# A Quaternion layer interleaved with an FFN: its biases moved from TensorE to VectorE, and its steps rearranged

**Profiler page.** The page is one execution under the profiler, slowest core; times in us unless marked ns, Lnnn a source line. Parts: engine busy times, 40 slices in busy tenths (PEclk is TensorE's granted clock), DMA queues, the critical chain, the costliest instruction groups (busy, mean ns, idle before and its releaser), DMA issues.

```text
span 4159.8 us, 55976 instructions; the slowest of 8 cores (4121.8 to 4159.8 us)
## 1 busy us (share of the span) xinstructions
PE 3883.8 (93%) x18808; PEld 1611.6 (39%) x18808; DVE 1721.3 (41%) x2567; ACT 1735.6 (42%) x1923; POOL 401.0 (10%) x701
## 2 busy tenths in 40 slices
PE   3799999999999879998999989999999999999999
PEld 1333333333333334443444433433333333343434
DVE  4355555555554522222222234453534344454431
ACT  4588888888888711111211212222222121212111
POOL 1100000000000011111111101010000001010111
PEclk8899999999999989999999989999999999999999
DMA  9411212210101157877776744655646464646485
GB/s 226 93 25 38 62 37 67 52 36 32 36 11 36 35 188 224 229 187 201 210 209 195 208 154 142 192 159 163 164 155 182 137 177 147 167 157 157 151 210 155
DMA packets 326467, 562.05 MB, mean 135 GB/s; under 512 B 186672, under 2 KB 186672, under 8 KB 323632
## 3 DMA queue, kind: packets, MB, share of 16 engines
q0 software_dynamic: 88112, 331.93, 28.4%
q1 hardware_dynamic: 238080, 226.54, 20.1%
HBM read 479.22 MB, written 85.98 MB: 136 GB/s over the span
## 4 chain that ended last, share of the span: by engine, by line
PE 51%; DMA 4%; DVE 3%; SPq 3%; ACT 2%; issue 2%; DVEq 0%; ACTq 0%; POOLq 0%
PE psG L1087 16%; PE psU L1087 16%; PE psX L1141 5%; PE psG L1107 5%; PE psU L1107 5%; SPq L739 2%; DMA xb<-x2s 2%; PE psX L1159 1%; PE psX L1144 1%; PE psX L1124 1%; DVE bns L842 1%; DVE bns L843 1%; ACT vals L1044 1%; DMA lnT<-xn 1%; DMA wr<-wgu 1%
## 5 line engine op out<-in xcount | busy, mean ns | idle before, releaser
L435 ACT ACTIVATE PT<-psL,negc 128x1024 bf16<-128x1024 f32 x1024 | 1105.0, 1115 | 175.9 <-PE psL L508 173.4
L1087 PE MATMUL psG<-lnT,wr 128*128 128x512 bf16 x3072 | 742.3, 385 | 66.1 <-DMA lnT<-xn 37.3
L1087 PE MATMUL psU<-lnT,wr 128*128 128x512 bf16 x3072 | 728.1, 380 | 0.0
L1039 ACT ACTIVATE gb<-psG 128x512 bf16<-128x512 f32 x384 | 229.5, 598 | 1153.6 <-PE psU L1087 1153.4
L943 DVE SCALAR_TENSOR_TENSOR hact<-psU,gb 128x512 bf16<-128x512 f32 x384 | 265.6, 692 | 913.9 <-ACT gb L1039 913.9
L508 PE MATMUL psL<-Q_all,K_fm 128*128 128x512 bf16 x2048 | 613.2, 381 | 6.9 <-ACT PT L435 2.6
L523 PE MATMUL psO<-PT,Vt 128*128 128x512 bf16 x2048 | 609.7, 379 | 0.0
L1087 PEld LDWEIGHTS psG<-lnT,wr 128*128 128x128 bf16 x3072 | 300.2, 99 | 442.0 <-issue 98.1
L1087 PEld LDWEIGHTS psU<-lnT,wr 128*128 128x128 bf16 x3072 | 301.7, 98 | 366.5 <-issue 7.2
L1107 PE MATMUL psG<-wr,hact 128*128 128x512 bf16 x1536 | 396.8, 381 | 20.2 <-DVE xr L860 16.7
L1107 PE MATMUL psU<-wr,hact 128*128 128x512 bf16 x1536 | 395.9, 380 | 0.0
(11 more groups left out here) (143 smaller groups left out, 3009.8 us busy)
## 6 DMA issues: line engine op xcount, KB each, us to landing
wr<-wgu POOLq DMA_DIRECT2D x384, 512.0 KB, 4.1
wr<-wd POOLq DMA_DIRECT2D x192, 512.0 KB, 4.3
xa<-x SPq DMA_DIRECT2D x64, 512.0 KB, 5.9
xb<-x2s SPq DMA_DIRECT2D x64, 512.0 KB, 9.2
x1s<-xa SPq DMA_DIRECT2D x32, 512.0 KB, 2.6
xb<-x1s SPq DMA_DIRECT2D x32, 512.0 KB, 9.5
xr<-x1s SPq DMA_DIRECT2D x64, 256.0 KB, 8.3
x2s<-xr SPq DMA_DIRECT2D x64, 256.0 KB, 5.5
```

The source lines that it names most:

```text
L435: E.activation(PT[e % NPT][:, :], psL[e % 2][:, :], AF.Exp, bias=negc[b % 2][:, :], scale=1.0).then_inc(exp_ok, 1)
L1039: E.activation(gb[k % 2][:, :], psG[k % 2][:, :], AF.Silu, bias=0.0, scale=S127).then_inc(silu_ok, 1)
L1087: i = E.matmul(ps[:, :], wr[m % NWR][:, o + c * 128:o + c * 128 + 128], lnT[:, c * 512:(c + 1) * 512], start=(c == 0), stop=(c == 7))
```

**Timings so far.**

| | before |
|---|---|
| device time, median of three (range) | 4184.85 us (4165.52 to 4239.76) |
| profiled execution's own time | 4161.37 us |
| its span on the slowest core | 4159.8 us |
| TensorE matmul (PE) busy | 3883.8 us, 93% |
| VectorE (DVE) busy | 1721.3 us, 41% |
| ScalarE (ACT) busy | 1735.6 us, 42% |
| GpSimd (POOL) busy | 401.0 us, 10% |
| mean granted TensorE clock of that core | 0.975 |

**Computes.**

```python
x = x + attn_a(layernorm(x))
x = x + ffn(layernorm(x))
x = x + attn_b(layernorm(x))
x = x + ffn(layernorm(x))

def ffn(x):                                   # hidden 3072, int weights / 127
    return (silu(x @ wg.T) * (x @ wu.T)) @ wd.T

def attn_b(x):                                # 256 quaternions a row
    keys = unit_norm((x @ Wk.T + bk).reshape(L, 256, 4))
    values = (x @ Wv.T + bv).reshape(L, 256, 4)
    memory = cumsum(quat_mul(values, keys), axis=0)
    r = quat_mul(memory, quat_conj(keys)).reshape(L, 1024) / sqrt(position)
    normed = layernorm(r) * ln_g + ln_b
    return x + (normed @ Wo.T + bo)           # x is the layernormed input here
```

**Patch.**

- The bias matmuls (a row of ones times the bias) go. VectorE adds the biases of keys and values as it evacuates them from psX, which ScalarE did before. The projection's bias, kept on all 128 partitions, joins the normalised input: xt = x * (1 + rstd) + bias, and the mean's term is added with psX.
- Running sums, their evacuation, column sums and retrieval move to earlier chunks (HM = 7 instead of 9, 10 and 13), and a running sum's evacuation to its own chunk instead of the next; ten instead of six of the 28 binding products run ahead of the pass.
- The statistics of the retrieved rows are taken in chunks 20 to 23, and the carry's update comes behind the chunks.
- The first Quaternion block is normalised in pass 5 instead of 6, and in pass 6, as in the others, keys and values come ahead of the second down half.
- The carry enters the running sums by a 128-row matrix with ones in row 0.
- Wo, Wk and Wv are loaded in 24 pieces, spread over the stream of FFN weights, instead of three bursts of four.

```diff
-NB0 = 6
+NB0 = 10
+HM = 7
...
+                def norm_block(p):
+                    return 0 if p == 5 else p - 6 if 7 <= p <= 13 else None
...
                 def sync(E):
...
-                            elif fronts(p):
-                                xload("1", 4 * (p - 6) + i)
+                            elif norm_block(p):
+                                xload("1", 4 * norm_block(p) + i)
...
-                        if p == 6:
+                        if p == 5:
                             for i in range(4):
                                 xload("1", i)
...
                 def gpsimd(E):
...
-                        if m in (60, 80, 100):
-                            for j in range(4):
-                                s = slice(j * 2048, (j + 1) * 2048)
-                                dst, src = {60: (Wgo, dWo), 80: (Wk, dWk), 100: (Wv, dWv)}[m]
-                                E.dma_start(dst[:, s], src[:, s]).then_inc(cw_ok, 16)
+                        if m % 5 == 0 and 40 <= m < 160:
+                            j = (m - 40) // 5
+                            dst, src = ((Wgo, dWo), (Wk, dWk), (Wv, dWv))[j // 8]
+                            c = slice(j % 8 * 1024, j % 8 * 1024 + 1024)
+                            E.dma_start(dst[:, c], src[:, c]).then_inc(cwo_ok if j < 8 else cwk_ok, 16)
...
                 def vector(E):
...
+                    def keyval(t):
+                        b = t // 4
+                        if b and t % 4 == 0:
+                            E.wait_ge(qs, 28 * 2 * b)
+                        for j, (dst, brow) in enumerate(((keys, bkp), (vals, bvp))):
+                            E.wait_ge(kv_ps, 2 * t + j + 1)
+                            E.tensor_tensor(dst[:, t % 4 * 1024:t % 4 * 1024 + 1024], psX[j][:, :], brow[:, :],
+                                            ALU.add).then_inc(kv_ok, 1)
...
                     def rest(t):
...
-                        E.tensor_scalar(xt[:, :], xt[:, :], r1p[:, t:t + 1], nmr["1"][:, t:t + 1],
-                                        ALU.mult, ALU.add).then_inc(ts_ok, 1)
+                        E.scalar_tensor_tensor(xt[:, :], xt[:, :], r1p[:, t:t + 1], bias[:, :],
+                                               ALU.mult, ALU.add).then_inc(ts_ok, 1)
...
-                            i = E.tensor_tensor(xt[:, h], psX[t % 2][:, h], xt[:, h], ALU.add)
+                            i = E.scalar_tensor_tensor(xt[:, h], psX[t % 2][:, h], nmr["1"][:, t:t + 1], xt[:, h],
+                                                       ALU.add, ALU.add)
...
-                                if fronts(p) and 9 <= hc <= 12:
-                                    xstats("1", 4 * (p - 6) + hc - 9)
-                                if hc >= 13:
-                                    for i in range(3 * (hc - 13), min(28, 3 * (hc - 13) + 3)):
+                                if norm_block(p) and HM <= hc < HM + 4:
+                                    xstats("1", 4 * norm_block(p) + hc - HM)
+                                if hc >= HM + 4:
+                                    for i in range(3 * (hc - HM - 4), min(28, 3 * (hc - HM - 4) + 3)):
                                         retrieve(b, i)
-                                if hc == 23:
-                                    carry_on(b)
+                                if hc >= 20:
+                                    if hc == 20:
+                                        E.wait_ge(qs, 28 * (2 * b + 2))
+                                    t = 4 * b + hc - 20
+                                    stats("r", t, bb[:, t % 4 * 1024:t % 4 * 1024 + 1024])
...
+                        if mids(p):
+                            negmean("r", 4 * b, 4, b + 1)
+                        if norm_block(p):
+                            negmean("1", 4 * norm_block(p), 4, norm_block(p) + 1)
+                            ones_plus(norm_block(p))
+                        if mids(p):
+                            carry_on(b)
+                        for i in range(4):
+                            residual(p, 0, i)
...
-                        if p == 6:
+                        if p == 5:
                             for t in range(4):
                                 xstats("1", t)
-                        if mids(p):
-                            E.wait_ge(qs, 28 * (2 * b + 2))
-                            for t in range(4 * b, 4 * b + 4):
-                                stats("r", t, bb[:, t % 4 * 1024:t % 4 * 1024 + 1024])
-                            negmean("r", 4 * b, 4, b + 1)
...
-                        if p == 6:
-                            for i in range(4):
-                                residual(p, 1, i)
                         if fronts(p):
+                            for t in range(4 * (p - 6), 4 * (p - 5)):
+                                keyval(t)
                             norms(p - 6)
                             unit(p - 6)
                             for i in range(NB0):
                                 bound(p - 6, i)
-                        if p != 6:
-                            for i in range(4):
-                                residual(p, 1, i)
+                        for i in range(4):
+                            residual(p, 1, i)
...
                 def scalar(E):
...
-                            if mids(p) and 10 <= hc <= 13:
-                                t = 4 * b + hc - 10
+                            if mids(p) and HM <= hc < HM + 4:
+                                t = 4 * b + hc - HM
                                 E.wait_ge(mem_ps, t + 1)
...
-                            for t in range(4 * f, 4 * f + 4):
-                                for j, dst in enumerate((keys, vals)):
-                                    E.wait_ge(kv_ps, 2 * t + j + 1)
-                                    E.activation(dst[:, t % 4 * 1024:t % 4 * 1024 + 1024], psX[j][:, :],
-                                                 AF.Identity, bias=0.0, scale=1.0).then_inc(kv_ok, 1)
...
                 def tensor(E):
...
                     def project(t):
...
-                            i = E.matmul(ps[:, h], ones_row[:, :], bias[0:1, h], start=False, stop=True,
-                                         skip_group_check=True)
...
                     def keyval(t):
...
-                                i = E.matmul(psX[j][:, h], ones_row[:, :], brow[0:1, h], start=False, stop=True,
-                                             skip_group_check=True)
...
                     def running(t):
...
-                            m = E.matmul(psX[0][:, h], ones_row[:, :], carry_bf[0:1, h], start=False, stop=True,
+                            m = E.matmul(psX[0][:, h], row0[:, :], carry_bf[:, h], start=False, stop=True,
...
-                            if mids(p) and 9 <= hc <= 12:
-                                running(4 * b + hc - 9)
-                            if mids(p) and hc == 13:
+                            if mids(p) and HM <= hc < HM + 4:
+                                running(4 * b + hc - HM)
+                            if mids(p) and hc == HM + 4:
                                 colsum(b)
                         down(p, 0)
...
                         if p == 6:
-                            down(p, 1)
...
-                        if p != 6:
-                            down(p, 1)
+                        down(p, 1)
```

More of the change, by code:

```diff
@@ L83, in build @@
         ones_col = T("ones_col", [128, 1], BF16)
-        ones_row = T("ones_row", [1, 128], BF16)
-        ident = T("ident", [128, 128], BF16)
         triu = T("triu", [128, 128], BF16)
@@ L170, in stage_a @@
                 res_ok = sem("a_res")
-                CONSTS = 8
+                CONSTS = 5
                 def xt_out(t):
@@ L213, in gpsimd @@
                     E.memset(ones_col[:, :], 1.0).then_inc(const_ok, 1)
-                    E.memset(ones_row[:, :], 1.0).then_inc(const_ok, 1)
-                    E.memset(ident[:, :], 1.0).then_inc(const_ok, 1)
                     E.memset(triu[:, :], 0.0).then_inc(const_ok, 1)
-                    E.wait_ge(const_ok, 6)
-                    E.affine_select(out=ident[:, :], in_=ident[:, :], compare_op=ALU.is_equal, fill=0.0,
-                                    base=0, pattern=[[-1, 128]], channel_multiplier=1).then_inc(const_ok, 1)
+                    E.wait_ge(const_ok, 4)
                     E.affine_select(out=triu[:, :], in_=triu[:, :], compare_op=ALU.is_gt, fill=1.0,
@@ L629, in stage_bcd @@
                 r1p = TB("r1p", [128, NT], F32)
[L630 to L634, removed]
+                carry = TB("carry", [128, 1024], F32)
+                carry_bf = TB("carry_bf", [128, 1024], BF16)
+                bkp = TB("bkp", [128, 1024], BF16)
+                bvp = TB("bvp", [128, 1024], BF16)
+                bias = TB("bias", [128, 1024], BF16)
+                row0 = TB("row0", [128, 128], BF16)
                 gcol = TB("gcol", [128, 8], F32)
@@ L649, in stage_bcd @@
```

(95 more changed lines are left out.)

**Outcome.** Change in run time: -4.6%.

The kernel after takes 3973.4 us (median of four runs), 0.954 of the time before, 95% interval 0.951 to 0.957: faster by 4.6%, some 190 us, where 112 us were forecast; the absolute time lies below the range of 4010 to 4100 us. Ratios, and the times and differences of the experiments, leave out executions in which a die ran at a lower clock (they then stand for 3970.72 us after and some 4162 us before; of one experiment a single execution is left, and no comparable trace).

What follows compares the result with a forecast made beforehand. From the seventh FFN pass on, TensorE was taken to bound the kernel. Terms 41 + 46 + 20 + 5 + 10 - 10 = 112 us, off about 4165 us, gave 4050 us, range 4010 to 4100.

Steps and rivals of the forecast that it cites:

- The bias matmuls: Keys, values and projection: removing 192 bias matmuls at 0.216 us each saves TensorE 41 us, all of it on the path.
- The waits on the running sums: TensorE's 24 waits on vals, 45.9 us: nearly all should go, as evacuation comes one matmul chunk earlier; 46 us gained.
- The first Quaternion block: Normalised a pass early, keys ahead of second down half: waits of 8.7 us behind hact and 11.7 us on xr go, 20 us.
- The weight loads in small pieces: TensorE's waits on wr: loading weights in small pieces should save most of 6.3 us, counted as 5 us.
- The projection and the new load on VectorE: Projection: earlier input load gains perhaps 10 us; VectorE's evacuations and longer first step per tile cost 10 us of new waits.
- The feared way to a slower kernel: VectorE holds up TensorE 15 us at each of eight pass ends, evacuations 15 us more: about 4290 us; slower 0.03.

**Why the prediction was right on the side and too small in the gain.**

The main cause of the measured 190 us is that TensorE, which bounds the second part of the kernel, lost its one-row matmuls: 192 that added biases, and 64 that added the carry and became full-sized. By the distances between starts they cost 93 us, against the 185 us by which the mean span of the cores fell. Waits of TensorE fell by another 64 us, and what is left fits a higher granted clock. The forecast of 112 us had the side and most of the waits right; it fell short by the price of a one-row matmul and by the clock.

- **The bias matmuls, predicted 41 us, "all of it on the path": the step that failed.** They were priced at 0.216 us, the pace of the full matmuls around them. Before the change eight full matmuls and one of a single row took 2.15 us, eight alone take 1.73 us: 0.42 us, 81 us for 192. Put back into the new kernel with one row they took 2.15 us a group again, with 128 rows 1.95 us. So it is the one row and not the number of matmuls. The delay falls half on the one-row matmul's start and half on that of the full one behind it, which points to the change of shape on the way in and out; one-row matmuls in a row, which would show it, were not run. The Trainium skill says under "Key Properties" in "TensorEngine Tiling (Array Packing)" that changing the tiling mode drains TensorE; the trace fits that with 0.1 us at each of the two changes, if a single row counts as such a change, which no run shows. Nor was all of it on the path: with the 192 put back alone the mean span grew by 49 us, since 29 us of waits on VectorE went away.
- **The carry, not in the sum.** The same price fell on the 64 carry matmuls: 0.2 us less each with 128 rows, 13 us.
- **The waits on the running sums, predicted 46 us: right.** All 24 waits for ScalarE to evacuate the previous running sum into vals are gone, 45.9 us. With the evacuation put back late in the new kernel 45.7 us of waits returned, and the mean span grew by 54 us.
- **The first Quaternion block, predicted 20 us: right where it was, but partly given back.** TensorE's 8.7 us behind hact (the FFN's product) and the 11.7 us on xr (the residual's rows, which free the PSUM buffers) are gone. But its normalisation now stands in pass 5, and there the DMA queue takes the block's loads and transposes ahead of the residual's load: VectorE waits 21.25 us for xr, and TensorE starts pass 6 12.0 us late.

```profile
2272.64 0.69 DVE L864 SCALAR_TENSOR_TENSOR xr<-psG,xr 128x512 f32<-128x512 f32 x1 [21.25 <-DMA xr<-x1s]
...
2274.19 3.26 PE L1101 MATMUL psG<-lnT,wr 128*128 128x512 bf16 x8 [12.01 <-DVE xr L864]
```

  The kernel before had a wait like it, 13.8 us, in an earlier pass, which is gone; that it came from the bursts of weight loads was not tried.
- **The weight loads in small pieces, predicted 5 us: right in size.** TensorE's waits for the FFN's weights fell from 7.8 to 0.6 us in the mean of the cores. No run changed the loads alone.
- **The projection and the new load on VectorE, predicted nil in sum (10 us gained, 10 us lost): the loss was twice as large.** VectorE waits 30 us for the late input instead of 66 us, and TensorE's waits at the projection fell by 7 us in the mean of the cores; those at keys and values rose by 21 us. They end with VectorE's projection sums and its evacuation of the keys; its first step per tile grew from 0.81 to 1.28 us, and the evacuations came on top. The feared way to a slower kernel, VectorE holding up TensorE at each of eight pass ends, did not come about: of waits on its residuals the slowest core has the one of 12.0 us.
- **The clock, not in the sum.** The mean granted clock rose from 0.976 to 0.984, worth up to 34 us. Before, TensorE stood 2.18 us for vals and soon after did eight matmuls in 3.34 us instead of 1.89 us, at a granted clock of 0.55, mostly the lower of its two levels:

```profile
2707.14 0.38 PE L1159 MATMUL psX<-bb,onesq 128*128 128x512 bf16 x1 [2.18 <-ACT vals L1044]
...
2708.84 3.34 PE L1087 MATMUL psG<-lnT,wr 128*128 128x512 bf16 x8
```

  On the eight cores it went so after 44 of 174 of these waits; with them back in the new kernel it went so after none, and the clock stays at 0.983 (the carry's one-row matmuls, which stood between such a wait and the eight, had gone too). In the old kernel the early evacuation alone gave 0.980 in a single execution, but with the one-row matmuls taken out as well it stays at 0.976. The step to 0.984 came only with the rearrangement, which against that kernel took away 20 us of waits at the projection, 25 us on xr in the down product and behind hact and 9 us for weights, and left those at keys and values 5 us longer. Which of them held the clock down was not separated.
- **That the small edits are not all.** Without the bias matmuls alone the old kernel gained only 32 us: its waits grew by 34 us, most of it for the projection and for keys and values, and its clock fell to 0.973. With the early evacuation and the full carry besides it gained 117 us, 2.8%. The remaining 1.8% are the rearrangement, by the traces 47 us of waits and the clock.

**What to carry to other kernels.**

Price a small matmul by the distance between starts around it, not by its duration or by its columns: here one matmul of a single row in a stream of full ones cost about as much as two full ones. Where another engine follows close behind, part of the work taken from TensorE turns into waits (here of 81 us 29 us in the new kernel, where putting the matmuls back made these waits go, and 34 us in the old), so look at what the other engine then lacks. When loads and transposes are moved to an earlier stage, look whose load they now precede in the same queue.

**What the runs showed of the hardware.**

A matmul with one row of weights, amid full ones, delayed its own start and that of its successor by 0.1 us each, with biases as with zeros. The Trainium skill, in the table of "Why this matters for your kernels" in "TensorE: Matmul & The Clock Gate", says that a single matmul of 32 rows takes the same time as one of 128. In the duration the traces agree for one row, 0.39 us against 0.38 us; in the distance between starts, amid full ones, they differ, 0.42 us against 0.22 us.

The granted clock depended on more than the length of one wait. In the kernel before, 44 of 174 waits for vals of 1.9 to 2.2 us were followed by eight matmuls in 2.4 to 3.6 us, the others by eight in 1.90 us; in the new kernel with the late evacuation all of 176 such waits were followed by eight in 1.89 us.
